# First convolution decoded to 16-bit integers in one ScalarE pass, squares of a pair in one operation, 13 pairs aggregated early

## The edit

The first convolution's results are kept as 16-bit integers in the same memory. One ScalarE pass scales PSUM by 1/2047 and converts to an integer on the way out; the sum that it accumulates is that of the unrounded values, so later operations take low/2047 off it. VectorE's decode of the low image always accumulates a sum. For the first 13 pairs one ScalarE operation squares and sums both images (1,568 elements), and their 13 entries are aggregated into one by VectorE ahead of the decode of pair 14 (counted from 0). The last three pairs have square sums for the high images and bn_stats for the low ones, the last pair in halves. The final bn_aggr reads 51 numbers a partition. The bits pass of the second convolution reads the integers. The first run of warm-up matmuls between the convolutions has 10 passes in place of 26. The second convolution's own decoding stays as it was.

```diff
@@ -44,9 +45,10 @@
 
 WARM_UP = (12, 22, 20, 12)
 START_WARM = 10
-GAP_1, GAP_2 = (26, 10), 9
-
-LOW_SUMMED = range(1, LAST - 2, 2)
+GAP_1, GAP_2 = (10, 10), 9
+
+WHOLE = PAIRS - 3
+AHEAD = 5
 PAD = SIDE + 2
...
@@ -279,10 +281,12 @@
         bnp = sb("bnp", [P, 4])
         bna = sb("bna", [P, 2, 2])
         bnv = sb("bnv", [P, 2, 5])
-        halves1, halves2 = 2 * (PAIRS - len(LOW_SUMMED)), 6
-        summed1, summed2 = PAIRS + len(LOW_SUMMED), IMAGES - 3
-        stats = sb("stats", [P, halves1 * 6 + IMAGES * 3])
-        moments = stats[:, halves1 * 6:].rearrange("p (m s) -> p m s", s=3)
+        half_entries = 6
+        summed2 = IMAGES - 3
+        stats = sb("stats", [P, half_entries * 6 + IMAGES * 3])
+        moments = stats[:, half_entries * 6:].rearrange("p (m s) -> p m s", s=3)
+        lows = sb("lows", [P, AHEAD + WHOLE])
+        per_pixel = sb("per_pixel", [P, AHEAD - 1])
         sums = sb("sums", [P, 2, IMAGES])
 
         words_ab = (IMAGES * T + IMAGES * T // 2 + PAD_RING * PAD * PAD // 2 + 2 * T + 2 * T + T // 2
@@ -295,10 +299,12 @@
         conv1, at = shared(arena, at, [P, IMAGES, T], F16)
         pads, at = shared(arena, at, [P, PAD_RING, PAD * PAD], F16)
         bits, at = shared(arena, at, [P, 2, 2 * T], F16)
+        squares1, _ = shared(arena, at, [P, 2, 2 * T], BF16)
         rounded, at = shared(arena, at, [P, 2, T])
         squares, at = shared(arena, at, [P, T], BF16)
         cw_bin, at = shared(arena, at, [P, P * TAPS], BF16)
         cw, at = shared(arena, at, [P, 2, TAPS * P], F16)
+        conv1i = conv1.rearrange("p n t -> p (n t)").bitcast(I16).rearrange("p (n t) -> p n t", t=T)
         assert at <= words_ab, (at, words_ab)
...
@@ -466,9 +472,9 @@
         def halves_of(v):
             return v.rearrange("p (b n) -> p b n", b=2)
 
-        def sums_1(g):
-
-            return PAIRS + LOW_SUMMED.index(g)
+        def sums_1(g, half=0):
+
+            return AHEAD + g if g < WHOLE else g - WHOLE + half
 
         def sums_2(g, high):
 
@@ -744,54 +750,59 @@
                 a_.activation(cw[:, c, 8 * P:], src[:, 1, 0:P // 2].bitcast(BF16), ACT.Copy,
                               scale=4.0).then_inc(s_cwok, 1)
 
-            def round_high(c, g, h0=0, h1=2):
-
-                act.wait_ge(s_conv, 2 * (c * PAIRS + g) + h1)
+            def round_high(g, h0=0, h1=2):
+
+                act.wait_ge(s_conv, 2 * (PAIRS + g) + h1)
                 a_.activation(halves_of(rounded[:, g % 2, :])[:, h0:h1], conv_ps[g % SLOTS_A][:, h0:h1, 0:HALF],
                               ACT.Copy, scale=1.0 / HIGH, bias=ROUND_EVEN).then_inc(s_rounded, h1 - h0)
 
-            def keep_high(c, g, h0=0, h1=2, total=None):
-
-                act.wait_ge(s_rounded, 2 * (c * PAIRS + g) + h1)
+            def keep_high(g, h0=0, h1=2):
+
+                act.wait_ge(s_rounded, 2 * g + h1)
                 a_.activation(halves_of(conv1[:, 2 * g + 1, :])[:, h0:h1], halves_of(rounded[:, g % 2, :])[:, h0:h1], ACT.Copy,
-                              bias=-ROUND_EVEN, accum_out=total).then_inc(s_upper, h1 - h0)
-
-            def square_sum(v, n):
-                return a_.activation(squares, v, ACT.Square, accum_out=sums[:, 1, n:n + 1])
+                              bias=-ROUND_EVEN).then_inc(s_upper, h1 - h0)
 
             squared = [0]
 
-            def high_squares(g):
+            def high_integers(g, h0=0, h1=2):
+
+                act.wait_ge(s_conv, 2 * g + h1)
+                at = sums_1(g, h0)
+                a_.activation(halves_of(conv1i[:, 2 * g + 1, :])[:, h0:h1], conv_ps[g % SLOTS_A][:, h0:h1, 0:HALF],
+                              ACT.Copy, scale=1.0 / HIGH, accum_out=sums[:, 0, at:at + 1]).then_inc(s_upper, h1 - h0)
+
+            def squares_1(v, n, size):
+
+                k = squared[0]
+                if k > 1:
+                    act.wait_ge(s_sums[0], k - 1)
+                squared[0] += 1
+                a_.activation(squares1[:, k % 2, 0:size], v, ACT.Square, accum_out=sums[:, 1, n:n + 1]).then_inc(s_sums[0], 1)
+
+            def pair_squares(g):
+
                 act.wait_ge(s_upper, 2 * g + 2)
-                if squared[0]:
-                    act.wait_ge(s_sums[0], squared[0])
-                squared[0] += 1
-                square_sum(conv1[:, 2 * g + 1, :], g).then_inc(s_sums[0], 1)
-
-            def low_squares(g):
-
                 act.wait_ge(s_low, 2 * g + 2)
-                act.wait_ge(s_sums[0], squared[0])
-                squared[0] += 1
-                square_sum(conv1[:, 2 * g, :], sums_1(g)).then_inc(s_sums[0], 1)
+                squares_1(conv1i[:, 2 * g:2 * g + 2, :].rearrange("p a n -> p (a n)"), sums_1(g), 2 * T)
+
+            def high_squares(g, h0=0, h1=2):
+
+                act.wait_ge(s_upper, 2 * g + h1)
+                squares_1(conv1i[:, 2 * g + 1, h0 * HALF:h1 * HALF], sums_1(g, h0), (h1 - h0) * HALF)
 
             keep_weights(0, psW)
             for g in range(LAST):
-                round_high(0, g)
-                if 0 < g < LAST - 1:
-                    high_squares(g - 1)
                 if g == (IMAGES * T // 2 - 2 * P * TAPS) // T:
                     act.wait_ge(s_cwbin, 2)
-                keep_high(0, g, total=sums[:, 0, g:g + 1])
-                if g - 1 in LOW_SUMMED:
-                    low_squares(g - 1)
-            round_high(0, LAST, 0, 1)
-            keep_high(0, LAST, 0, 1, sums[:, 0, LAST:LAST + 1])
-            high_squares(LAST - 2)
-            round_high(0, LAST, 1, 2)
-            keep_high(0, LAST, 1, 2, sums[:, 0, summed1:summed1 + 1])
-            high_squares(LAST - 1)
-            high_squares(LAST)
+                high_integers(g)
+                if 0 < g <= WHOLE:
+                    pair_squares(g - 1)
+                if g >= WHOLE:
+                    high_squares(g)
+            high_integers(LAST, 0, 1)
+            high_squares(LAST, 0, 1)
+            high_integers(LAST, 1, 2)
+            high_squares(LAST, 1, 2)
             keep_weights(1, psA)
             act.wait_ge(s_rowsT, 1)
             a_.activation(wqkc[:, :, :], psW[:, 0, P:P + 2 * UNITS].rearrange("p (a e) -> p a e", a=2), ACT.Copy)
@@ -800,6 +811,7 @@
             act.wait_ge(s_cwok, 3)
             act.wait_ge(s_bnok, 1)
 
+            act.wait_ge(s_sums[0], squared[0])
             squared[0] = 0
 
             def residual_squares(g, high):
@@ -807,21 +819,23 @@
                 if squared[0]:
                     act.wait_ge(s_sums[1], squared[0])
                 squared[0] += 1
-                square_sum(xres[:, 2 * g + high, :], sums_2(g, high)).then_inc(s_sums[1], 1)
+                at = sums_2(g, high)
+                a_.activation(squares, xres[:, 2 * g + high, :], ACT.Square, accum_out=sums[:, 1, at:at + 1]
+                              ).then_inc(s_sums[1], 1)
 
             for g in range(LAST):
                 if g >= 2:
                     act.wait_ge(s_resid[1], 2 * (g - 1))
-                round_high(1, g)
+                round_high(g)
                 if g > 0:
                     residual_squares(g - 1, 1)
-                keep_high(1, g)
+                keep_high(g)
                 if g > 2:
                     residual_squares(g - 2, 0)
             act.wait_ge(s_resid[1], 2 * (LAST - 1))
             for side in range(2):
-                round_high(1, LAST, side, side + 1)
-                keep_high(1, LAST, side, side + 1)
+                round_high(LAST, side, side + 1)
+                keep_high(LAST, side, side + 1)
             residual_squares(LAST - 1, 1)
             residual_squares(LAST - 1, 0)
             residual_squares(LAST, 1)
@@ -977,10 +991,10 @@
             def low_image(g, h0=0, h1=2):
 
                 dve.wait_ge(s_upper, 2 * g + h1)
-                v_.scalar_tensor_tensor(halves_of(conv1[:, 2 * g, :])[:, h0:h1], halves_of(conv1[:, 2 * g + 1, :])[:, h0:h1], -HIGH,
+                at = sums_1(g, h0)
+                v_.scalar_tensor_tensor(halves_of(conv1i[:, 2 * g, :])[:, h0:h1], halves_of(conv1i[:, 2 * g + 1, :])[:, h0:h1], -HIGH,
                                         conv_ps[g % SLOTS_A][:, h0:h1, 0:HALF], ALU.mult, ALU.add,
-                                        accum_out=sums[:, 0, sums_1(g):sums_1(g) + 1] if g in LOW_SUMMED else None
-                                        ).then_inc(s_low, h1 - h0)
+                                        accum_out=lows[:, at:at + 1]).then_inc(s_low, h1 - h0)
 
             entry = [0]
 
...
@@ -1010,37 +1024,45 @@
                                  rows_of(bits[:, 0, T + t0:T + t1]), ALU.add).then_inc(s_padok if t0 else s_padtop, 1)
             sign_pair(1)
             pack(0, 1)
-            for g in range(LAST):
-                if g == LATE_W2 + 2:
-                    sign_w(1)
-                if g + 2 < PAIRS:
-                    sign_pair(g + 2)
-                if g + 2 < PAIRS:
-                    pack(0, g + 2)
-                if g > 0 and g - 1 not in LOW_SUMMED:
```

(112 more changed lines are left out.)

## The program it belongs to

```python
def binarize(x):
    return jnp.where(x >= 0, 1.0, -1.0).astype(x.dtype)

# x: (32, 128, 28, 28) float32
residual = x
out = conv3x3(binarize(x), binarize(w1))
out = batchnorm_train(out, gamma1, beta1)      # mean and variance over all 32 images
out = jnp.clip(out, -1.0, 1.0)
out = conv3x3(binarize(out), binarize(w2))
out = out + residual
out = batchnorm_train(out, gamma2, beta2)
x = jnp.clip(out, -1.0, 1.0)
t = _to_tokens(x)
t = t + banded_attention(_ln_t(t))             # window of 32 tokens
t = t + mixture_of_experts(_ln_t(t))           # 8 experts, 2 per token
x = _from_tokens(t, x)
```

## Baseline

| | before |
|---|---|
| time, median of 3 runs | 284.78 us (284.1 to 285.07) |
| profiled execution, span of the slowest core (3) | 284.0 us |
| spans of the eight cores | 279.5 to 284.0 us |
| TensorE matmul, busy | 258.2 us (91%) |
| VectorE, busy | 244.4 us (86%) |
| ScalarE, busy | 208.7 us (73%) |

### Profiler output for the unedited kernel

One profiled execution on the slowest core, in us unless ns is written; L12 is line 12 of the kernel. 1 busy time (PEld: TensorE's weight loads), 2 busy tenths in 40 slices (PEclk: granted clock), 3 DMA queues, 4 the chain that ended last, 5 costly groups with the idle time before them and its releaser, 6 DMA issues.

```text
span 284.0 us, 5090 instructions; the slowest of 8 cores (279.5 to 284.0 us)
## 1 busy us (share of the span) xinstructions
PE 258.2 (91%) x1681; PEld 151.0 (53%) x1681; DVE 244.4 (86%) x610; ACT 208.7 (73%) x386; POOL 59.0 (21%) x77
## 2 busy tenths in 40 slices
PE   7699999997999999988896597879999999999995
PEld 3255555564555555545661253545666666766552
DVE  2468999998799999987999999886979989999684
ACT  2338999894479999999689488877775676867751
POOL 8300000004100000002754669051062030110000
PEclk9979999999999999999999979999999999999999
DMA  7999999200000000000000000053707435174370
GB/s 191 295 317 327 324 325 319 40 2 0 0 0 5 0 0 2 0 0 5 0 3 0 2 0 0 0 141 92 228 3 256 128 133 185 74 256 114 148 284 28
DMA packets 12202, 30.00 MB, mean 106 GB/s; under 512 B 2216, under 2 KB 6032, under 8 KB 12176
## 3 DMA queue, kind: packets, MB, share of 16 engines
q1 hardware_dynamic: 12176, 29.69, 33.2%
HBM read 27.98 MB, written 1.71 MB: 105 GB/s over the span
## 4 chain that ended last, share of the span: by engine, by line
PE 53%; DVE 14%; issue 11%; ACT 9%; DMA 6%; POOL 4%; SPq 0%; DVEq 0%; ACTq 0%; POOLq 0%
PE psA L1352 8%; PE psX L1563 7%; PE psW L1352 7%; PE psF L1352 6%; PE psX L1352 6%; ACT arena L862 4%; DMA arena<-in_x_dram 4%; DMA arena<-token_weights 2%; DVE arena L532 2%; PE psA L1485 2%; ACT arena L760 2%; POOL arena L722 1%; DVE arena L1294 1%; PE psA L1538 1%; PE psX L1538 1%
## 5 line engine op out<-in xcount | busy, mean ns | idle before, releaser
L760 ACT ACTIVATE arena<-arena 128x784 bf16<-128x784 f32 (+1 forms) x51 | 43.3, 849 | 0.3
L1294 DVE TENSOR_TENSOR arena<-arena 128x392 f32<-128x392 f32 x64 | 35.4, 579 | 3.2 <-DMA arena<-token_weights 1.2
L1563 PE MATMUL psX<-arena,w2f 128*128 128x392 f32 x92 | 36.8, 496 | 0.5 <-DVE arena L1294 0.4
L1352 PE MATMUL psW<-arena 128*128 128x392 f16 x144 | 27.4, 347 | 1.9 <-DVE arena L974 1.9
L1352 PE MATMUL psA<-arena 128*128 128x392 f16 x144 | 25.9, 333 | 2.3 <-DVE arena L974 1.6
L756 ACT ACTIVATE arena<-arena 128x784 f16<-128x784 f32 (+1 forms) x34 | 27.6, 811 | 0.4
L1352 PE MATMUL psX<-arena 128*128 128x392 f16 x144 | 25.8, 333 | 0.1
L1352 PE MATMUL psF<-arena 128*128 128x392 f16 x144 | 25.8, 332 | 0.0
L862 ACT ACTIVATE arena<-arena,bh 128x1568 f32<-128x1568 f32 x16 | 24.6, 1595 | 1.6 <-DVE arena L532 1.6
L676 POOL TENSOR_TENSOR bnv<-bnv,neg_half 128x1 f32<-128x1 f32 x2 | 1.2, 578 | 114.9 <-DVE bnv L1049 114.9
L932 ACT ACTIVATE arena<-psA,rwT 128x392 f32<-128x392 f32 x32 | 18.6, 582 | 5.4 <-PE psA L1540 4.8
(11 more groups left out here) (229 smaller groups left out, 609.3 us busy)
## 6 DMA issues: line engine op xcount, KB each, us to landing
arena<-token_weights SPq DMA_DIRECT2D x16, 784.0 KB, 7.0
arena<-in_x_dram SPq DMA_DIRECT2D x15, 784.0 KB, 19.1
out_dram<-arena SPq DMA_DIRECT2D x7, 196.0 KB, 8.1
arena<-in_L_conv_w_dram SPq DMA_DIRECT2D x2, 576.0 KB, 10.8
w1f<-in_L_ffn_w_dram SPq DMA_DIRECT2D x1, 512.0 KB, 16.8
w2f<-in_L_ffn_w_dram SPq DMA_DIRECT2D x1, 512.0 KB, 17.3
arena<-in_x_dram SPq DMA_DIRECT2D x1, 420.0 KB, 5.2
arena<-in_x_dram SPq DMA_DIRECT2D x1, 364.0 KB, 7.3
```

Source lines behind the costliest of these rows:

```text
L760: return a_.activation(squares, v, ACT.Square, accum_out=sums[:, 1, n:n + 1])
L1294: v_.tensor_tensor(weighed[:, v % WEIGHED_RING, :], hidden[:, v % HIDDEN_RING, :], spread[:, b % SPREAD_RING, j * HALF:(j + 1) * HALF], AL ...
L1352: ins = mm(dst[:, b, 0:HALF], cw[:, c, k * P:(k + 1) * P], pad[:, b * ROWS + k // 3:b * ROWS + k // 3 + ROWS, k % 3:k % 3 + SIDE], start=( ...
L1563: mm(acc[:, 0:HALF], w2f[:, j, :], weighed[:, v % WEIGHED_RING, :], start=False, stop=(j == EXPERTS - 1)).then_inc(s_down, 1)
```

## Measured

The edit hardly moved the run time (-0.42%).

| | before | after |
|---|---|---|
| time, median | 284.46 us (20 runs) | 283.23 us (20 runs) |
| ratio after to before | | 0.9958, 95% interval 0.9944 to 0.9972 |
| span of the profiled core | 284.0 us (core 3) | 280.9 us (core 1) |
| gap between the convolutions, every core | 8.69 to 8.71 us | 7.45 to 7.46 us |
| second convolution, every core | 56.06 to 56.09 us | 56.07 to 56.08 us |

The kernel became 1.23 us faster, 0.42%. The gap is counted here from the first transpose behind the last matmul of the first convolution to the first matmul of the second, on each core. The spans of single profiles differ by several microseconds between cores of one kernel (278.8 to 280.9 us after), so the spans say less about the change than the gap does.

What follows compares the result with a forecast made beforehand. TensorE bounds the first convolution, so VectorE's chain in the gap counts: 0.7 us from the decode, 0.6 us from the aggregation, 0.1 us back, 0.2 us of stalls, together 1.4 us. Forecast 283.4 us, range 282.5 to 284.8 us.

Steps and rivals of the forecast that it cites:

- shortens nothing in the middle of the convolutions: First convolution: TensorE's matmuls are the limit, so removing the 0.85 us ScalarE pass, squares and moments gains at most some 0.2 us.
- only the gap counts: Between the convolutions: the chain on VectorE from the last matmul, about 61.7 us, to 70.44 us decides the time.
- 0.2 us of stalls: Middle of the first convolution: at most some 0.2 us of small stalls goes.
- the 9.7 us for three pairs: First convolution: TensorE's matmuls follow each other without idle time, taking 9.7 us for three pairs.
- The terms of the gap: Between the convolutions: earlier last decode gains 0.7 us, shorter aggregation 0.6 us; a short operation and memset lose 0.1 us.
- the memset: Ahead of the bits pass in the gap: a memset and one more short operation give back 0.1 us.
- what would delay the last decode: End of the first convolution: ScalarE is ready near 62.3 us, but VectorE delays the last half image to about 63.1 us.
- the earlier decode: Gap's start: with one ScalarE pass the last half image is decoded at about 63.1, not 63.83 us, gaining 0.7 us.
- the shorter aggregation: VectorE in the gap: reading 51 numbers in place of 186 takes about 0.4 us, not 0.99 us, gaining 0.6 us.
- the shorter warm-up: Between the convolutions: 16 fewer passes leave TensorE idle under 2 us, with its clock expected unchanged.
- The way to a slower kernel: Second convolution: integer bits pass near 1.6 us, some 0.9 us on 14 pairs, about 296 us; slower by over 0.3%: 0.11.

## Review

### Why the prediction was right

The prediction was 283.4 us, 1.4 us less than before; the kernel took 283.23 us against 284.46 us, 1.23 us less, a ratio of 0.9958 (0.9944 to 0.9972). The main cause is the single ScalarE pass for the high image. Added alone to the kernel before, it shortened the gap between the convolutions from 8.70 us to 7.50 us on four of the eight cores, and to between 7.56 and 7.94 us on the other four; the whole change brings it to 7.46 us on all. The rest of the change with two passes made the gap longer than before, 11.05 us, because two passes and joint squares take ScalarE 3.15 us a pair where the matmuls take 3.06 us.

**Where the change acts.** The prediction said that the removed work shortens nothing in the middle of the convolutions and that only the gap counts, beside 0.2 us of stalls. That was right. ScalarE and VectorE lost 8.3 us and 5.6 us of busy time, the second convolution's length stayed at 56.07 us, and the gap fell by 1.24 us on all eight cores. TensorE's wait of 0.2 us for a pack between 30 and 58 us, there on every core before, is gone on every core after. That makes 1.4 us on every core; the measured 1.2 us agrees with it, as its interval reaches from 0.8 to 1.6 us. One row was misread on the way, without consequence: the 9.7 us for three pairs add up matmuls that overlap, and a pair's matmuls start 3.06 us apart, so three pairs take 9.2 us.

**The terms of the gap.** They were missed in size, though their sum fitted:

| step of the gap | before | after | taken off | predicted |
|---|---|---|---|---|
| first transpose to decode of the last half image | 2.10 us | 1.61 us | 0.49 us | 0.7 us |
| that decode to the aggregation | 2.08 us | 1.92 us | 0.16 us | -0.1 us (a loss, with the memset) |
| start of the aggregation to the operation behind it | 1.03 us | 0.42 us | 0.61 us | 0.6 us |
| from there to the first matmul | 3.50 us | 3.51 us | -0.01 us | 0 |

The aggregation came out as the two durations before (0.99 us for 186 numbers, 0.71 us for 123) gave it: 0.39 us for 51. The prediction named VectorE as what would delay the last decode, and that was right: ScalarE had the half image 0.72 us behind the first transpose, and VectorE took it 1.61 us behind, where 1.4 us were expected. The first row fell short and the second went better than expected, and one operation has a part in both: a bn_stats of 0.57 us, of the last pair's first half, stood behind the last decode before and now stands ahead of it. The two rows together took off 0.65 us, where 0.6 us were predicted. The memset ran beside the bits pass and cost nothing.

**Adding the terms up.** The table is right as an account of the chain, but not as a list of causes, and there the prediction credited the wrong parts. It gave the earlier decode 0.7 us and the shorter aggregation 0.6 us. Put in alone, the single pass took 1.20 us off the gap on four cores and 0.76 to 1.14 us on the others. On the four, VectorE decoded the last half image 0.89 us behind the first transpose, earlier than the whole change's 1.61 us, then paid 0.99 us for the aggregation and reached the same gap within 0.05 us. So joint squares and the new statistics take 0.6 us off the aggregation and give nearly all of it back ahead of it; as a mean of the eight cores they bring 0.15 us (7.61 to 7.46 us). The sum fitted because its terms were priced along the chain with all parts in place.

Where it is given back can be seen in the traces. The decode of pair 14 starts 1.78 us ahead of the first transpose with one pass alone and 1.50 us ahead of it in the changed kernel. Without the early aggregation it is 1.68 us, so 0.18 us of this is the aggregation made ahead. The other 0.10 us goes with ScalarE, which squares pair 12 and the high image of pair 13 before it takes up pair 14: it begins with that 0.37 us behind the end of its matmuls in the whole change (57.84 us against 57.47 us, where the next pair's matmuls begin), and 0.26 us behind with one pass alone. From the decode of pair 14 to the aggregation it is then 5.03 us in the changed kernel and 4.76 us with one pass alone. Four short operations stand behind the last bn_stats there and take 0.85 us, where two took 0.51 us. How much each of them, the accumulator reads and the order has of this was not tried.

**Early aggregation.** Without it, with its 13 entries in the last aggregation, the gap was 7.44 us against 7.46 us. The last aggregation took 0.55 us for 87 numbers, 0.16 us more, and 0.18 us of delay ahead of the decode of pair 14 went. It moves work and gains nothing here.

**The warm-up.** The prediction took the shorter warm-up for harmless. With 26 passes in place of 10 the gap stayed at 7.45 us on seven cores and was 7.55 us on one, where a late load of constants delayed the passes, and the granted clock was 1.00 with 10 passes:

```profile
64.00:66.00 2.00, 1.32 (x8) 1.00 0.00 0
66.00:68.00 2.00, 0.54 (x5) 1.00 0.00 0
68.00:70.00 2.00, 2.00 (x12) 1.00 0.00 0
```

These are windows of the changed kernel: from and to, length, TensorE busy and its matmuls, granted clock, DMA share, GB/s. TensorE is busy for 0.54 us of the 2 us from 66 to 68 us, and its clock stays at 2.4 GHz.

**The way to a slower kernel.** The risk named was a bits pass at one element a cycle on integers, near 1.6 us, which VectorE could not have hidden in the second convolution. It took 685 ns for 1,568 elements of either type. The Trainium skill ("VectorE: DVE Perf Modes", section "What auto-detection actually checks") has the engine take its faster modes by the width of the elements and their step and, with one source, by whether source and destination are in SBUF and how their dimensions divide. Both types are 16 bits wide, so by that rule the pass keeps its pace, and the trace agrees.

### What to carry to other kernels

Work taken off an engine that keeps just behind the limiting one brought nothing in the stage (ScalarE only waited longer, 7.3 us in place of 2.8 us), and 1.2 us at the stage's end. So look at which queue the last tile stands in, there and not in the busy shares. When several parts of a change shorten one chain, one part can hand the wait on to the next engine, so their prices from the trace don't add up as causes; put one part in alone before the others are credited. Summing up early gained nothing here, as VectorE had no idle time ahead of the last images and the work came back as delay.

### What the runs showed of the hardware

With two ScalarE passes in the changed kernel TensorE idled 3.34 us in the gap, and the clock fell to half, 1.2 GHz, which it had not done after idle times of 1.22 and 1.46 us in the changed kernel. The ten warm-up passes behind it took 3.15 us where ten took 1.83 us at full clock. Timeline of core 2, and windows of it with the columns as above:

```profile
65.45 1.83 PE L1359 MATMUL psF<-arena,ident 128*128 128x392 f16 x10 [1.30 <-DVE arena L998]
...
70.62 3.15 PE L1359 MATMUL psF<-arena,ident 128*128 128x392 f16 x10 [3.34 <-DVE bnv L1074]
```

```profile
66.00:70.00 4.00, 1.28 (x8) 0.99 0.02 4
70.00:73.00 3.00, 2.38 (x8) 0.50 0.00 0
73.00:75.00 2.00, 1.85 (x11) 0.92 0.00 0
```

On this core the clock was back before the second convolution, whose length was 56.06 us. On core 1 it wasn't, and the convolution took 58.21 us; on core 3 it took 57.27 us. The Trainium skill ("TensorE: Matmul & The Clock Gate", section "What's actually happening") names the same two levels, 1.2 GHz for an idle array and 2.4 GHz for a busy one.

The time of VectorE's aggregation went with the numbers that it reads: 0.33 us for 39, 0.39 us for 51, 0.55 us for 87, 0.71 us for 123 and 0.99 us for 186 numbers a partition. An estimate from these is 0.16 us and 4.5 ns a number.
